# The product of A with the mixed input: from the batch stage into the recurrence of a decoder layer

### What is the reference?

```python
def step(carry, xs):
    r, state = carry
    qt, kt, vt = xs
    r = decay * r + kt * vt
    retained = (qt * r).reshape(B, D)
    inp = retained @ Wi.T + bi
    gate = jax.nn.sigmoid(inp @ Wg.T + bg)
    blended = gate * state + (1.0 - gate) * inp
    state = jnp.tanh(blended @ A.T + inp @ Bm.T)
    out = state @ Wo.T + bo
    return ((r, state), out)
```

### Which lines change?

The product with A is taken out of step 14. The mix of each batch is stored to HBM. A first half of it (time steps 0 to 127) is loaded in the last slots of the batch stage, a second half during the first recurrence chunks. In the recurrence every time step does one of the four products of A with the mix of the next chunk (128 x 128 weights, 128 columns: four time steps of 32 sequences, read with a stride), and the chunk's two transposes go to its first two steps. Three PSUM banks hold chunks instead of two. A's three parts are made on GpSimd instead of VectorE. Tiles of the batch stage share one region with the second half of the mix, and the rows of x3 are placed with an offset of half the pool. The diff, cut to its core:

```diff
+        mix_dram = nc.dram_tensor("mix_parts", (B, D, S), F32).ap()
...
+        late = sb("late", [P, KD * B * S // 2])
...
+        mix_half = [t.rearrange("p (k b t) -> p k b t", k=KD, b=B) for t in (pool[:, 0:8192], late[:, :])]
...
+        cbank = [bank[0], bank[1], bank[5]]
...
+        HALF = S // 8
+        def x3_at(c):
+            return (c + HALF) % (2 * HALF)
...
+            pl.wait_ge(V("setup_e"), 3)
+            pl.tensor_scalar(qf[:, :, :], AT[:, :, :], -2.0 / GATE_SCALE, None, ALU.mult).then_inc(V("a_scaled"), 1)
+            pl.wait_ge(V("a_scaled"), 1)
+            pl.tensor_copy(Apart[:, 0], qf[:, :, :]).then_inc(V("a_parts"), 1)
+            pl.wait_ge(V("a_parts"), 1)
+            pl.tensor_tensor(qres[:, :, :], qf[:, :, :], Apart[:, 0], ALU.subtract).then_inc(V("a_scaled"), 1)
+            pl.wait_ge(V("a_scaled"), 2)
+            pl.tensor_copy(Apart[:, 1], qres[:, :, :]).then_inc(V("a_parts"), 1)
+            pl.wait_ge(V("a_parts"), 2)
+            pl.tensor_tensor(Apart[:, 2], qres[:, :, :], Apart[:, 1], ALU.subtract).then_inc(V("a_parts"), 1)
...
+            def load_mix(half, k, b0, b1, signal):
+                sp.dma_start(mix_half[half][:, k, b0:b1, :],
+                             mix_dram[b0:b1, k * P:(k + 1) * P, half * S // 2:(half + 1) * S // 2]
+                             .rearrange("b p t -> p b t")).then_inc(V(signal), 16)
...
+                if s.batch(GATE) == B - 4:
+                    sp.wait_ge(V("scores_ready"), STEPS * (B - 2))
+                    sp.wait_ge(V("mix_stored"), 16 * (B - 4))
+                    load_mix(0, 0, 0, B - 4, "early_mix")
+                if s.batch(GATE) == B - 2:
+                    sp.wait_ge(V("scores_ready"), STEPS * B)
+                    sp.wait_ge(V("mix_stored"), 16 * (B - 2))
+                    load_mix(0, 0, B - 4, B - 2, "early_mix")
+                    load_mix(0, 1, 0, B - 2, "early_mix")
+                if s.active(GATE):
+                    sp.wait_ge(V("mixed"), s.count(GATE, 1, 1))
+                    sp.dma_start(mix_dram[s.batch(GATE)].rearrange("(k p) t -> p k t", p=P), mix[:, :, :])\
+                      .then_inc(V("mix_stored"), 16)
...
+            sp.wait_ge(V("mix_stored"), 16 * B)
+            for k in range(KD):
+                load_mix(0, k, B - 2, B, "early_mix")
...
+            def load_late(n, c):
+                if n == 0 and c == 2:
+                    sp.wait_ge(V("a_parts"), 3)
+                    sp.wait_ge(V("gate_ready"), B)
+                    sp.wait_ge(V("d_drive"), B)
+                if 2 <= 4 * n + c < 2 + B // 2:
+                    piece = 4 * n + c - 2
+                    k, b = piece // (B // 4), 4 * (piece % (B // 4))
+                    load_mix(1, k, b, b + 4, "late_mix")
...
-                    if step in (12, 14) and s.active(GATE):
-                        w, act = (BmT, inp) if step == 12 else (AT, mix)
-                        if act is inp:
-                            bank_free(pe, D1_ORDER, s, 2)
-                        else:
-                            pe.wait_ge(V("mixed"), s.count(GATE, 1, 1))
+                    if step == 12 and s.active(GATE):
+                        bank_free(pe, D1_ORDER, s, 2)
                         for m in range(KD):
                             for k in range(KD):
-                                ins = pe.matmul(dbank[1][:, m * D:(m + 1) * D], act[:, k, m * P:(m + 1) * P],
-                                                w[:, k, :], start=(act is inp and m == 0 and k == 0),
-                                                stop=(act is mix and k == KD - 1), skip_group_check=True)
-                        if act is mix:
-                            ins.then_inc(V("d_drive"), 1)
+                                ins = pe.matmul(dbank[1][:, m * D:(m + 1) * D], inp[:, k, m * P:(m + 1) * P],
+                                                BmT[:, k, :], start=(k == 0), stop=(k == KD - 1))
+                        ins.then_inc(V("d_drive"), 1)
...
-            def turn_drive(n, i):
-                pe.wait_ge(dblk_loaded[i % 2], n * 32 + 16 * (i // 2 + 1))
-                for m in range(KD):
-                    ins = pe.matmul(mbank[i % 2][:, m * P:(m + 1) * P], dblk[:, i % 2, m * P:(m + 1) * P], ident[:, :],
-                                    start=(m == 0), stop=False, is_transpose=True, skip_group_check=True)
-                ins.then_inc(V("drive_turned"), 1)
+            def turn_drive(c, m):
+                if m == 0:
+                    pe.wait_ge(dblk_loaded[c % 2], 16 * (c // 2 + 1))
+                ins = pe.matmul(cbank[c % 3][:, m * P:(m + 1) * P], dblk[:, c % 2, m * P:(m + 1) * P], ident[:, :],
+                                start=(m == 0), stop=False, is_transpose=True, skip_group_check=True)
+                if m == KD - 1:
+                    ins.then_inc(V("drive_turned"), 1)
+            def mix_product(c, m, k):
+                if c == 0 and m == 0 and k == 0:
+                    pe.wait_ge(V("early_mix"), 16 * 5)
+                if c == HALF and m == 0 and k == 0:
+                    pe.wait_ge(V("late_mix"), 16 * (B // 2))
+                t = 4 * (c % HALF)
+                pe.matmul(cbank[c % 3][:, m * P:(m + 1) * P].rearrange("p (t b) -> p t b", b=B),
+                          AT[:, k, m * P:(m + 1) * P], mix_half[c // HALF][:, k, :, t:t + 4].rearrange("p b t -> p t b"),
+                          start=False, stop=False, skip_group_check=True)
+            def fill_chunk(c, piece):
+                if piece < KD:
+                    turn_drive(c, piece)
+                mix_product(c, piece // KD, piece % KD)
...
-                    acc = mbank[i % 2][:, 0:KD * P].rearrange("p (m t b) -> p m t b", m=KD, b=B)[:, :, q4, :]
-                    if q4 == 2 and not (last and i == 3):
-                        turn_drive(n, i + 1)
+                    c = 4 * n + i
+                    acc = cbank[c % 3][:, 0:KD * P].rearrange("p (m t b) -> p m t b", m=KD, b=B)[:, :, q4, :]
+                    if not (last and i == 3):
+                        fill_chunk(c + 1, q4)
...
-            turn_drive(0, 0)
+            for piece in range(4):
+                fill_chunk(0, piece)
...
-                    if step == 15 and s.active(GATE):
+                    if step == 14 and s.active(GATE):
...
-                            wait(dve, V("d_drive"), s.count(GATE, 1, 0))
+                            wait(dve, V("mix_stored"), s.count(GATE, 16, 0))
...
-            dve.wait_ge(V("d_drive"), B)
-            dve.tensor_scalar(inp[:, :, :], AT[:, :, :], -2.0 / GATE_SCALE, None, ALU.mult).then_inc(V("a_scaled"), 1)
-            dve.wait_ge(V("a_scaled"), 1)
-            dve.tensor_copy(Apart[:, 0], inp[:, :, :]).then_inc(V("a_parts"), 1)
-            dve.wait_ge(V("a_parts"), 1)
-            dve.tensor_tensor(mix[:, :, :], inp[:, :, :], Apart[:, 0], ALU.subtract).then_inc(V("a_scaled"), 1)
-            dve.wait_ge(V("a_scaled"), 2)
-            dve.tensor_copy(Apart[:, 1], mix[:, :, :]).then_inc(V("a_parts"), 1)
-            dve.wait_ge(V("a_parts"), 2)
-            dve.tensor_tensor(Apart[:, 2], mix[:, :, :], Apart[:, 1], ALU.subtract).then_inc(V("a_parts"), 1)
```

More of the change, by code:

```diff
@@ L132, in bass_decoder_layer, with early @@
         drive_dram = nc.dram_tensor("drive_rows", (S, B, D), F32).ap()
+        mix_dram = nc.dram_tensor("mix_parts", (B, D, S), F32).ap()
         ident = sb("ident", [P, P])
         identb = sb("identb", [P, P], BF16)
-        wq_sb = sb("wq_sb", [P, KD, D])
-        wkv_sb = sb("wkv_sb", [P, KD, P])
-        wo_sb = sb("wo_sb", [P, KD, D])
+        late = sb("late", [P, KD * B * S // 2])
+        views = {}
+        def early(name, shape, dt=F32):
+            words = shape[0]
+            for n in shape[1:]:
+                words *= n
+            at, words = sum(views.values()), words * mybir.dt.size(dt) // 4
+            views[name] = words
+            names = "abc"[:len(shape)]
+            flat = late[:, at:at + words]
+            flat = flat if dt is F32 else flat.bitcast(dt)
+            if len(shape) == 1:
+                return flat
+            return flat.rearrange(f"p ({' '.join(names)}) -> p {' '.join(names)}", **dict(zip(names, shape)))
+        wq_sb = early("wq_sb", [KD, D])
+        wkv_sb = early("wkv_sb", [KD, P])
+        wo_sb = early("wo_sb", [KD, D])
         WiT = sb("WiT", [P, KD, D])
@@ L167, in bass_decoder_layer @@
         ln1 = sb("ln1", [P, KD, 8])
[L168 to L176, removed]
+        xhatT = early("xhatT", [KD, S])
+        qf = early("qf", [KD, S])
+        qres = early("qres", [KD, S])
+        qpart = early("qpart", [3, KD, S], BF16)
+        kf = early("kf", [3, S])
+        kh = early("kh", [2, S], BF16)
+        kb = early("kb", [RING, S], BF16)
+        vst = early("vst", [RING, KD, 32])
+        mx = early("mx", [2, P])
         mneg = sb("mneg", [32, P], BF16)
-        pvs = sb("pvs", [P, 2 * S])
+        pvs = early("pvs", [2 * S])
```

(18 more changed lines are left out.)

### What does the profiler show before the change?

One profiled execution on the slowest core, in us unless ns is written; L12 is line 12 of the kernel. 1 busy time (PEld: TensorE's weight loads), 2 busy tenths in 40 slices (PEclk: granted clock), 3 DMA queues, 4 the chain that ended last, 5 costly groups with the idle time before them and its releaser, 6 DMA issues.

```text
span 1302.5 us, 32452 instructions
## 1 busy us (share of the span) xinstructions
PE 1166.6 (90%) x12281; PEld 878.9 (67%) x12281; DVE 959.6 (74%) x3147; ACT 650.8 (50%) x1481; POOL 315.4 (24%) x492
## 2 busy tenths in 40 slices
PE   2667999999999999999999999988688888888888
PEld 1434777777777777777777777666577676767778
DVE  2756778877777787788777777734688888888878
ACT  1234565565666566656655665563233333333346
POOL 1102222232323223222323232212011111111161
PEclk7878999999999999999999999999799999999979
DMA  7355446544654565465456545210211111121115
GB/s 131 54 85 86 91 90 101 110 88 98 103 111 78 106 103 103 90 102 115 82 100 104 106 82 96 56 49 33 66 56 55 51 55 55 51 58 52 49 60 203
DMA packets 152385, 109.51 MB, mean 84 GB/s; under 512 B 15015, under 2 KB 148135, under 8 KB 152231
## 3 DMA queue, kind: packets, MB, share of 16 engines
q1 hardware_dynamic: 150240, 107.33, 40.6%
q10 hardware_dynamic: 1990, 0.12, 0.1%
HBM read 69.39 MB, written 37.75 MB: 82 GB/s over the span
## 4 chain that ended last, share of the span: by engine, by line
PE 71%; DVE 15%; issue 5%; DMA 4%; ACT 4%; SPq 1%; POOL 1%; DVEq 0%; POOLq 0%; ACTq 0%
PE bank L508 13%; PE bank L682 11%; PE bank L522 9%; PE bank L633 8%; PE bank L544 7%; PE bank L556 7%; PE bank L603 4%; DVE uh L1082 4%; PE bank L500 4%; ACT xres L738 3%; DMA pool<-q_parts 3%; DVE mx L964 2%; DVE ln L1058 2%; DVE rT L978 2%; PE bank L651 1%
## 5 line engine op out<-in xcount | busy, mean ns | idle before, releaser
L964 DVE TENSOR_REDUCE mx<-bank 128x2 f32<-128x512 f32 x512 | 346.9, 684 | 200.6 <-PE bank L556 199.6
L738 ACT ACTIVATE pool<-bank 128x512 f32<-128x512 f32 x512 | 298.9, 599 | 312.2 <-PE bank L544 310.4
L556 PE MATMUL bank<-kb,pool 96*128 96x256 bf16 x1024 | 200.6, 278 | 42.3 <-DMA pool<-q_parts 29.4
L544 PE MATMUL bank<-pool,kb 97*128 97x512 bf16 x512 | 195.5, 384 | 1.7 <-ACT pool L738 1.6
L556 PEld LDWEIGHTS bank<-kb,pool 96*128 96x128 bf16 x1024 | 98.7, 99 | 136.1 <-DMA pool<-q_parts 31.9
L682 PE MATMUL bank<-uh,Apart 128*128 128x32 f16 x3072 | 120.4, 179 | 51.3 <-DVE uh L1082 46.5
L738 ACT ACTIVATE xres<-bank 128x64 f32<-128x64 f32 x256 | 57.1, 223 | 217.6 <-PE bank L682 217.6
L682 PEld LDWEIGHTS bank<-uh,Apart 128*128 128x128 bf16 x3072 | 95.8, 97 | 99.7 <-DVE uh L1082 99.3
L522 PE MATMUL bank<-pool,vst 128*32 128x256 f32 x2048 | 126.3, 388 | 0.7 <-ACT pool L738 0.7
L304 POOL TENSOR_SCALAR ln<-ln 128x2 f32<-128x2 f32 x64 | 14.1, 220 | 465.3 <-DVE ln L924 465.3
L651 PE MATMUL bank<-WoT,xhat 128*128 128x128 f32 x512 | 122.2, 326 | 0.0
(11 more groups left out here) (129 smaller groups left out, 2158.5 us busy)
## 6 DMA issues: line engine op xcount, KB each, us to landing
pool<-q_parts SPq DMA_DIRECT2D x192, 128.0 KB, 5.0
q_parts<-qpart SPq DMA_DIRECT2D x32, 384.0 KB, 2.8
xin<-in_x_dram SPq DMA_DIRECT2D x32, 256.0 KB, 6.6
xres<-in_x_dram SPq DMA_DIRECT2D x32, 256.0 KB, 3.0
cin<-in_ctx_dram SPq DMA_DIRECT2D x32, 256.0 KB, 3.3
x_rows<-xres SPq DMA_DIRECT2D x32, 256.0 KB, 2.2
drive_rows<-drive SPq DMA_DIRECT2D x32, 256.0 KB, 2.1
cin<-drive_rows SPq DMA_DIRECT2D x64, 128.0 KB, 2.1
```

The lines of the kernel that those rows point to most:

```text
L544: pe.matmul(sbank[step % 2][:, :], kb[0:MROW + 1, r, kt * P:(kt + 1) * P], qx[0:MROW + 1, r, h:h + 2, :], start=True, stop=True).then_inc( ...
L556: ins = pe.matmul(mbank[step % 2][:, e * S:(e + 1) * S], qx[0:MROW, r, h + e, m * P:(m + 1) * P], kb[0:MROW, r, :], start=True, stop=True)
L738: act.activation(dst, src, func, **kw).then_inc(V(signal), 1)
L964: dve.tensor_reduce(mx[:, s.ring(MAXES, 2), H * m + h:H * m + h + 2], mbank[step % 2][:, :].rearrange("p (e q) -> p e q", e=2), AX_X, ALU. ...
```

### What were the times without the change?

| | before |
|---|---|
| median time | 1304.35 us |
| profiled execution, its own time | 1304.31 us |
| its span in the profile | 1302.5 us |
| mean granted TensorE clock | 0.957 of full speed |
| busy: TensorE, VectorE, ScalarE, GpSimd | 1166.6, 959.6, 650.8, 315.4 us |
| window 64 to 840 us (batch stage): TensorE, VectorE busy | 748.43, 594.27 of 776 us |
| window 1000 to 1210 us (recurrence): TensorE, VectorE busy | 177.25, 169.31 of 210 us |
| chain that ended last: products with mix or inp, line 633 | 8% of the span |

### What happened to the run time?

The edit hardly moved the run time (+0.47%).

The changed kernel takes 1311.12 us (median of 20 runs, 1306.74 to 1314.35) where the kernel before takes 1304.51 us in the same comparison (20 runs, 1302.80 to 1307.82). The ratio is 1.0047 with an interval of 1.0037 to 1.0057: slower by 6.1 us by that ratio. Of the 20 runs, four took 1306.7 to 1307.9 us at a mean granted TensorE clock of 0.968 to 0.970, sixteen took 1309.0 to 1314.4 us at 0.962 to 0.967. The profiled execution, one of the sixteen, took 1311.74 us with a span of 1309.9 us, 7.4 us more than the span before.

What follows compares the result with a forecast made beforehand. The prediction took TensorE as the limit where the product goes away (748.43 of 776 us busy). It summed 1304.35 - 3 - 6 + 5 to about 1300 us and took 1298 us, range 1284 to 1312.

Steps and rivals of the forecast that it cites:

- the full slots: 28 full slots of the batch stage: removing the product gains 0.1 us each, 3 us, since TensorE waits for VectorE's maxima.
- the last four slots: Last four batch-stage slots, with no maxima left: removing the product gains up to 1.7 us each, 6 us.
- the passage: Between batch stage and recurrence: drive ready 2 us sooner, but last mix stored and loaded and four products first: zero.
- A product in the recurrence: Added 128-column product in every recurrence step: about 0.22 us for two records, fitting the 0.73 us gap at full clock.
- The half clock: Recurrence at half clock about a tenth of the time: some 0.25 us for 20 to 30 steps, 5 us or more lost.
- strongest way to a slower kernel: Recurrence: strided reads or weight loads don't hide, 0.05 to 0.1 us on each of 256 steps, ending at 1312 to 1325 us.

### Why was the prediction wrong?

The kernel became about 0.5% slower (1311.12 us for 1304.51, ratio 1.0047). The forecast was 1298 us, faster, from four terms: 3 us from the full slots, 6 us from the last four slots, nothing at the passage, and 5 us lost in the recurrence. Between the two traces, one execution of each kernel, the batch stage gave 0.1 us where 9 us were forecast. The passage, from the last weigh products (probabilities times v) of the batch stage to the first state matmul of the recurrence, cost 5.9 us. The recurrence cost 1.7 us. The main cause of the loss is the passage, 5.9 of the 7.4 us between the two traces; the second is the strided read of the mix, 4.0 us, of which the recurrence gave 2 us back. The gain that was to outweigh them, in the batch stage, came to nothing on balance. The measured 1311 us lie inside the forecast's range of 1284 to 1312, but on the other side of the kernel before.

**The passage was forecast at zero; this step failed, and it makes the loss.** The argument was that the drive is ready 2 us sooner, and the mix must be stored and loaded. The 2 us were there (2.2 us). The argument left out what stands on the same queue and in the same tile. The bulk load of 30 batches' mix (about 2 MB) was issued ahead of the store of the second-last mix. The store took 6.52 us to issue, and the last mix, which reuses the tile, began 4.0 us after its inputs were there. With the stores issued first and nothing else changed, the store took 0.47 us to issue and the kernel 1309.60 us, ratio 1.0022 for 1.0047, 3.3 us less. Four products of the first chunk and the first transpose and product of the second add another 2.4 us ahead of the first step; with the products left out of the kernel it is 0.3 us. The Trainium skill, "DMA: Bandwidth & Descriptors", section "Queues, rings and completion order", says that descriptors of one engine's ring are consumed in ring order; the trace agrees, with small stores behind a bulk load on one queue.

**A product in the recurrence was taken at 0.22 us; it is 0.43 to 0.48 us.** The forecast took half of what a record of 256 columns takes. But the product reads the mix with 512 bytes between neighbouring columns. With the same number of products reading neighbours, it took 0.22 us in the fullest step, all steps came to 1.27 us, the recurrence fell from 328.8 to 324.8 us, and the kernel took 1306.98 us, ratio 1.0007. So the work does fit into the gap of 0.73 us, as forecast, and the stride makes it not fit. The Trainium skill, "SBUF — State Buffer", section "Door 1: The DMA port swizzle", states that SBUF has 16-byte lines and that full bandwidth needs repeated hits in one line; this read has one hit of 4 bytes in each line, and takes twice as long at full clock. The runs show the price of the stride; they tried no other distance.

**The half clock was forecast to cost 5 us in the recurrence; there it cost none, and it came in the batch stage instead.** In the recurrence, with the products, TensorE has no gap (30.00 us busy in 30), and the granted clock rises from 0.94 to 1.00. The ten steps of 1.47 to 1.48 us become four of 1.35 to 1.46 us, which is about 1.4 us of the 2 us that the recurrence gave back; so 4.0 us of strided reading show as 2.1 us from first to last tanh. In the batch stage the removed product leaves gaps, and in the changed kernel's execution weigh products ran at half clock (3.38 and 3.59 us for 1.93). In another execution without the product, that of the kernel with the stores first, no such row appeared, and the last weigh products began at 882.00 us instead of 886.16 us: 4.2 us. Such rows appear in four of the six kept traces without a product in that place and in none of the three with one, so the gaps allow them and don't force them.

**The full slots were forecast to gain 0.1 us each, and did.** A slot took 25.42 us for 25.51: VectorE's maxima and scans set the slot's end, so a product of 1.73 us was worth 0.1. Putting products of the same size back, used by nothing, moved the kernel by 0.5 us only (1313.74 us where the kernel before had 1306.44 us, ratio 1.0051 for 1.0047): the slots took 25.51 us again, and the half clock in the gaps was gone. Moving one scan of VectorE away took 6.8 us from the changed kernel and nothing clear from the kernel before (ratio 0.9997).

**The last four slots were forecast at 6 us; they gave 2.5.** The weigh products that began at 833.08 us before began at 835.47 us, the last ones at 886.16 us for 886.30. The argument was that no maxima are left there, so that TensorE alone sets the time. But it then waits for ScalarE's exponentials, 1.08 us ahead of the last weigh products where it was 0.69 us, and a slot got 0.69 us shorter and not 1.7. Another 2.2 us lie behind the last weigh products, as the drive that is ready sooner, which the forecast had counted at the passage. In the execution with the stores first, without those weigh products at half clock, all slots up to that point gave 4.3 us (882.00 us for 886.30) and not 9.

The forecast's strongest way to a slower kernel, that the strided reads don't hide, was real, but smaller than it said (0.035 us on half of the steps, where it said 0.05 to 0.1 us on all), and the larger loss was in a place that it had at zero.

### What carries over to other kernels?

Before a busy engine's work is moved, look at what the others do in the same stretch: if one of them runs without a pause from before the work to behind it, the work is worth only the difference of the two. Where that engine has nothing left to do, a third one can set the time. Gaps that the removed work leaves can cost clock, and work that fills gaps can give it back. Where one phase gives way to the next, follow each tile and each queue: a bulk transfer issued ahead of a small store whose tile is needed again is paid in full, so small stores go first. And cost a matmul by the pattern in which it reads as well as by its columns; a layout that the other engine likes can double it.

### What did the runs show of the hardware?

- A float32 matmul of 128 columns whose moving operand is read at 512 bytes' distance advanced by 0.20 to 0.27 us a record at full clock, mostly 0.22. With neighbouring elements it was 0.11 us, or 0.19 us for the first one behind the state matmuls. At half clock the two took 0.22 and 0.21 us, and the stretch from the first transpose to the first state matmul 2.84 and 2.80 us.
- The granted clock went with TensorE's gaps, but not strictly. It was 0.94 with 25.41 us busy in 30, 1.00 with 30.00 busy, and 1.00 with contiguous products and small gaps (29.57 us busy in 30). With the products left out, two executions of the same recurrence showed 0.96 and 0.87 over it. The Trainium skill, "TensorE: Matmul & The Clock Gate", Part 1, says that the throttled state is the default and activity releases it; the first three rows agree.
- The changed kernel's 20 times spread over 7.6 us, those of the kernel before over 5.0 us. The four runs under 1308 us had a mean granted clock of 0.968 to 0.970, the sixteen others 0.962 to 0.967. The kept traces of the changed kernel and of its variants at full clock in the recurrence fit this: 0.965 in the two with weigh products at half clock, 0.968 and 0.969 in the three without. That this makes the whole spread was not shown.
